# A mixture-of-experts layer: expert outputs summed in HBM by adding scatters, and each expert pair run in four stages over a longer stretch

## What was changed

Pair outputs no longer go to rows of their own in HBM. A buffer of one row for each token, zeroed beforehand, takes them: for each pair GpSimd issues two indirect transfers that add `ye`'s rows into it, first those of one expert, then, when these have landed, those of the other; a slot without a token gets an index past the bound and is left out. `ye` is written again when both have landed. After the last pair five ordinary loads bring the sums of all 16 tiles; VectorE adds one tile of sums with one operation and does all the gating. The pairs have four stages instead of three, the turning of the gathered rows being one by itself, and their places go through units 12 and 13 as well. In the last two tiles VectorE multiplies by sigma and adds straight from the bank. Some VectorE, GpSimd and TensorE operations of the first layer norm and of the routing change their place in the order.

```diff
-    ye_dram = nc.dram_tensor("expert_rows", (E * CAP + P, H), F32, kind="Internal").ap()
+    sums_dram = nc.dram_tensor("expert_sums", (B * T, H), F32, kind="Internal").ap()
...
+        sum_at = ([scr[:, k * H:(k + 1) * H] for k in range(8)] + [scd[:, k * H:(k + 1) * H] for k in range(4)]
+                  + [scr[:, k * H:(k + 1) * H] for k in range(8, 11)] + [scd[:, 4 * H:5 * H]])
...
-        LAST_ON_DVE = (3, 7, 11, 12, 13, 14, 15)
-        LAST_ON_POOL = [i for i in range(NT) if i not in LAST_ON_DVE]
-        ORDER_OUT = (0, 3, 1, 2, 4, 7, 5, 6, 8, 9, 11, 10, 12, 13, 14, 15)
+        JOINS = {(2, 2): (0, 1, 2, 3), (2, 3): (4, 5), (3, 0): (6, 7, 8), (3, 1): (9, 10, 11, 12), (3, 2): (13, 14, 15)}
+        GATES = {(2, 3): (0, 1, 2, 3), (3, 1): (4, 5), (3, 2): (6, 7, 8, 9)}
+        JOINED_FIRST = 12
...
-        PLACES = [(u, k) for u in range(PAIRS_FROM[0], MERGE) for k in range(2 * PARTS[UNITS[u][0]] + GT)
+        PLACES = [(u, k) for u in range(PAIRS_FROM[0], MERGE + 2) for k in range(2 * PARTS[UNITS[u][0]] + GT)
                   if (u, k) >= PAIRS_FROM]
-        STAGES = 3 * NP + 1
+        STAGES = 4 * NP
         stages_at = {}
         for s in range(STAGES):
-            stages_at.setdefault(PLACES[s * len(PLACES) // STAGES], []).append(divmod(s - 1, 3))
+            stages_at.setdefault(PLACES[s * len(PLACES) // STAGES], []).append(divmod(s, 4))
...
+        FOUR_FROM = tile(len(PARTS) - 1, 2, 0)
+        LAST_TAKEN = tile(len(PARTS) - 1, NG - 1, 0)
         def taken(p, g, m):
             n = tile(p, g, m)
-            return (ytmp + [xg, ye])[n % 4] if p == len(PARTS) - 1 else ytmp[n % 2]
+            return (ytmp + [xg, ye])[n % 4] if n >= FOUR_FROM else ytmp[n % 2]
...
-                sp.dma_start(ye_dram[E * CAP:E * CAP + P, :], ye[:, :]).then_inc(zero_sent, 16)
+                for i in range(NT):
+                    sp.dma_start(sums_dram[i * P:(i + 1) * P, :], ye[:, :]).then_inc(zero_sent, 16)
                 sp.wait_ge(hot_used, 2 * NG)
                 sp.wait_ge(slotw_ok, 1)
                 load_gate_up(0)
                 load_down(0)
-                sp.wait_ge(zero_sent, 16)
-                sp.sem_inc(ye_free, 1)
                 for j in range(NP):
                     if j + 1 < NP:
                         sp.wait_ge(eg_full, j + 1)
                         load_gate_up(j + 1)
                         sp.wait_ge(ey_full, j + 1)
                         load_down(j + 1)
-                    if NP // 2 + 1 <= j < NP // 2 + 4:
+                    if NP // 2 - 1 <= j < NP // 2 + 2:
                         sp.wait_ge(wlo_ok, splits(3, 0))
-                        load_shared(sp, 3, (j - NP // 2 - 1,))
-                    sp.wait_ge(ye_ok, j + 1)
-                    sp.dma_start(ye_dram[j * P:(j + 1) * P, :], ye[:, :]).then_inc(ye_sent, 16)
-                    sp.wait_ge(ye_sent, 16 * (j + 1))
-                    sp.sem_inc(ye_free, 1)
-                for i in ORDER_OUT:
-                    if i in LAST_ON_DVE:
-                        sp.wait_ge(final_ok, LAST_ON_DVE.index(i) + 1)
-                    else:
-                        sp.wait_ge(y_used, LAST_ON_POOL.index(i) + 1)
+                        load_shared(sp, 3, (j - NP // 2 + 1,))
+                sp.wait_ge(added, 32 * NP)
+                for k, (i, n) in enumerate(((0, 4), (4, 4), (8, 4), (12, 3), (15, 1))):
+                    at = sums_dram[i * P:(i + n) * P, :].rearrange("(i p) h -> p i h", p=P)
+                    w, lo = (scd, 0) if i == 8 else (scd, 4 * H) if i == 15 else (scr, 8 * H if i == 12 else i * H)
+                    sp.dma_start(w[:, lo:lo + n * H].rearrange("p (i h) -> p i h", h=H), at).then_inc(y_in[k], 16)
+                for i in range(NT):
+                    sp.wait_ge(final_ok, i + 1)
                     sp.dma_start(out_rows[:, i, :], xres[:, i, :]).then_inc(out_done, 16)
                 sp.wait_ge(out_done, 16 * NT)
...
+                first_rstd(4)
                 for t in range(STEPS):
                     if t < NT:
                         mixed_rstd(t)
                     if 0 <= t - 5 < NT:
                         out_rstd(t - 5)
                     if t == 0:
-                        first_rstd(4)
...
-                pool.wait_ge(tab_ok, 1)
-                for j in range(NP):
+                pool.wait_ge(tab_ok, 2)
+                def add_rows(j):
+                    pool.wait_ge(ye_ok, j + 1)
+                    for e in range(2):
+                        if j or e:
+                            pool.wait_ge(added, 16 * (2 * j + e))
+                        n = (e + 1) * CAP
+                        gp.indirect_dma_start(sums_dram[:, :], bass.IndirectOffsetOnAxis(slot_to[0:n, e, j:j + 1], axis=0),
+                                              ye[0:n, :], None, bounds_check=B * T - 1, oob_is_err=False,
+                                              compute_op=ALU.add).then_inc(added, 16)
+                def fetch_rows(j):
                     if j:
                         pool.wait_ge(et_full, 2 * j - 1)
                     gp.indirect_dma_start(xg[:, :], None, h2_dram[:, :],
                                           bass.IndirectOffsetOnAxis(slot_tok[:, j:j + 1], axis=0)).then_inc(xg_in, 16)
-                pool.wait_ge(ey_full, NP)
-                pool.wait_ge(ye_free, NP + 1)
-                def close(i):
-                    pool.wait_ge(y_read, i + 1)
-                    pool.wait_ge(x_acc, tile(len(PARTS) - 1, 0, i) - FIRST_TAKEN + 1)
-                    gp.tensor_tensor(xres[:, i, :], xres[:, i, :], gate_b[:, i // BT, :], ALU.mult).then_inc(y_used, 1)
-                for i in range(NT):
-                    if i >= NY:
-                        pool.wait_ge(y_read, i - NY + 1)
-                    for k in range(TOP_K):
-                        gp.indirect_dma_start(yg[i % NY][:, k, :], None, ye_dram[:, :],
-                                              bass.IndirectOffsetOnAxis(y_idx[:, i, k:k + 1], axis=0),
-                                              bounds_check=E * CAP + P - 1, oob_is_err=False).then_inc(y_in[i % NY], 16)
-                    if 0 <= i - 6 < len(LAST_ON_POOL):
-                        close(LAST_ON_POOL[i - 6])
-                for i in LAST_ON_POOL[NT - 6:]:
-                    close(i)
+                fetch_rows(0)
+                fetch_rows(1)
+                pool.wait_ge(zero_sent, 16 * NT)
+                for j in range(NP):
+                    if j + 2 < NP:
+                        fetch_rows(j + 2)
+                    add_rows(j)
...
                 def pair_out(j):
                     act.wait_ge(ey_full, j + 1)
-                    act.wait_ge(ye_free, j + 1)
                     if j == 0:
-                        act.wait_ge(tab_ok, 2)
+                        act.wait_ge(tab_ok, 3)
+                        act.wait_ge(zero_sent, 16 * NT)
+                    else:
+                        act.wait_ge(added, 32 * j)
                     a.activation(ye[:, :], eyB[:, :], ACT.Copy, scale=slot_w[:, j:j + 1]).then_inc(ye_ok, 1)
...
                 def take_tile(p, g, m):
-                    n, i, late = tile(p, g, m), g * GT + m, p == len(PARTS) - 1
+                    n, i = tile(p, g, m), g * GT + m
+                    if n >= LAST_TAKEN:
+                        return
                     act.wait_ge(d_full[m % 2], n // 2 + 1)
-                    held = n - FIRST_TAKEN - (4 if late and n >= tile(p, 0, 2) else 2) + 1
-                    if late and n < tile(p, 1, 0):
-                        act.wait_ge(ye_free, NP + 1)
+                    held = n - FIRST_TAKEN - (4 if n >= FOUR_FROM + 2 else 2) + 1
+                    if n == FOUR_FROM + 2:
+                        act.wait_ge(added, 32 * NP)
...
+                first_rows(HB + 2)
+                first_rows(HB + 3)
...
+                    if n >= LAST_TAKEN:
+                        dve.wait_ge(d_full[m % 2], n // 2 + 1)
+                        dve.wait_ge(y_read, i + 1)
+                        v.scalar_tensor_tensor(xres[:, i, :], dB[m % 2][:, :], sigma[:, i:i + 1], xres[:, i, :],
+                                               ALU.mult, ALU.add).then_inc(d_used[m % 2], 1)
+                        return
                     dve.wait_ge(d_used[m % 2], n // 2 + 2)
                     if p == 0:
                         dve.wait_ge(xs_ok, i + 1)
                     before = tile(p - 1, g, m) - FIRST_TAKEN + 1
-                    if p and before > 0:
+                    if p == len(PARTS) - 1 and i >= JOINED_FIRST:
+                        dve.wait_ge(y_read, i + 1)
+                    elif p and before > 0:
                         dve.wait_ge(x_acc, before)
-                    if p == len(PARTS) - 1 and join_first(g, m):
+                    v.tensor_tensor(xres[:, i, :], taken(p, g, m)[:, :], xres[:, i, :], ALU.add).then_inc(x_acc, 1)
+                def last_gate(i):
+                    n = tile(len(PARTS) - 1, 0, i)
```

(139 more changed lines are left out.)

## The program it belongs to

```python
probs = softmax(x @ Wr); topw, topi = top_k(probs, 4); topw /= topw.sum(-1)
shared = silu(x @ Wsg) * (x @ Wsu) @ Wsd          # 1408 wide
shared = shared * sigmoid(x @ Wse)
pos = rank of the token within its expert         # capacity 64
xe = zeros(E, CAP, h).at[sel, pos].add(x[tok] * valid)
ye = (silu(xe @ Wg) * (xe @ Wu)) @ Wd             # 352 wide, per expert
out = shared.at[tok].add(ye[sel, pos] * w * valid)
x = x + gb * out
```

## Baseline

| what | value |
|---|---|
| median of 3 runs | 750.3 us (747.75 to 751.67) |
| profiled execution | 753.79 us, span 751.6 us |
| PE busy | 685.0 us (91%) |
| DVE busy | 401.0 us (53%) |
| ACT busy | 296.5 us (39%) |
| POOL busy | 223.0 us (30%) |
| mean granted TensorE clock | 0.971 of full speed |
| HBM read, written | 110.83 MB, 12.85 MB |

### Profiler output for the unedited kernel

The page is one execution under the profiler, slowest core; times in us unless marked ns, Lnnn a source line. Parts: engine busy times, 40 slices in busy tenths (PEclk is TensorE's granted clock), DMA queues, the critical chain, the costliest instruction groups (busy, mean ns, idle before and its releaser), DMA issues.

```text
span 751.6 us, 9183 instructions
## 1 busy us (share of the span) xinstructions
PE 685.0 (91%) x3297; PEld 476.0 (63%) x3297; DVE 401.0 (53%) x735; ACT 296.5 (39%) x565; POOL 223.0 (30%) x217
## 2 busy tenths in 40 slices
PE   4798888999998799999999999999998999998894
PEld 3565656777666567886665655565564566686673
DVE  3758759678588857762224222122122133688897
ACT  3434785665746623323225333133232143323311
POOL 1254464745436200001000001001000002788883
PEclk9789998999999999999999999999999999999998
DMA  8750000000131004007777877767988772666664
GB/s 270 258 197 0 1 15 28 15 29 15 42 134 63 14 1 140 1 1 258 269 284 291 321 277 263 272 248 284 310 303 302 267 267 80 181 173 193 210 189 147
DMA packets 48328, 124.27 MB, mean 165 GB/s; under 512 B 6152, under 2 KB 10268, under 8 KB 48284
## 3 DMA queue, kind: packets, MB, share of 16 engines
q1 hardware_dynamic: 41884, 102.72, 38.4%
q0 software_dynamic: 6400, 20.98, 9.9%
HBM read 110.83 MB, written 12.85 MB: 165 GB/s over the span
## 4 chain that ended last, share of the span: by engine, by line
PE 37%; DVE 10%; DMA 9%; issue 7%; ACT 3%; POOL 2%; SPq 1%; DVEq 0%; POOLq 0%; ACTq 0%
PE bank L1663 14%; PE bank L1718 9%; PE bank L1675 7%; PE bank L1735 5%; DMA expert_rows<-ye 4%; DMA egu<-in_L_ffn_Wu_dram 3%; DVE egu L1361 2%; ACT xsH L851 1%; DVE prod L1207 1%; DMA xg<-h_rows,slot_tok 1%; DVE ed L1361 1%; DVE egu L1362 1%; PE bank L1706 1%; PE bank L1766 1%; ACT prodH L865 1%
## 5 line engine op out<-in xcount | busy, mean ns | idle before, releaser
L1663 PE MATMUL bank<-xsH,wguH 128*128 128x512 f32 x352 | 144.1, 409 | 7.4 <-issue 2.9
L1663 PE MATMUL bank<-xsL,wguH 128*128 128x512 f32 x352 | 138.3, 393 | 0.0
L1663 PE MATMUL bank<-xsH,wguL 128*128 128x512 f32 x352 | 138.0, 392 | 0.0
L668 POOL DMA_INDIRECT xg<-h_rows,slot_tok x16 | 15.4, 962 | 334.6 <-PE bank L1706 242.1
L1718 PE MATMUL bank<-egu,xeT 128*64 128x352 f32 x512 | 82.6, 477 | 8.9 <-DMA egu<-in_L_ffn_Wu_dram 8.8
L1663 PEld LDWEIGHTS bank<-xsH,wguH 128*128 128x128 f32 x352 | 66.7, 189 | 33.7 <-issue 15.1
L1675 PE MATMUL bank<-wdH,prodH 128*128 128x512 f32 x176 | 74.2, 421 | 12.1 <-DVE prodL L1209 9.6
L865 ACT ACTIVATE prodH<-prod 128x512 fp32r<-128x512 f32 x38 | 24.0, 631 | 140.3 <-DVE prod L1207 133.9
L1663 PEld LDWEIGHTS bank<-xsL,wguH 128*128 128x128 f32 x352 | 66.4, 189 | 14.7
L1663 PEld LDWEIGHTS bank<-xsH,wguL 128*128 128x128 f32 x352 | 66.6, 189 | 12.9 <-issue 0.7
L1207 DVE TENSOR_TENSOR prod<-bank,silu 128x512 f32<-128x512 f32 x38 | 26.2, 688 | 83.3 <-PE bank L1663 60.2
(11 more groups left out here) (225 smaller groups left out, 1117.5 us busy)
## 6 DMA issues: line engine op xcount, KB each, us to landing
egu<-in_L_ffn_Wg_dram SPq DMA_DIRECT2D x32, 704.0 KB
egu<-in_L_ffn_Wu_dram SPq DMA_DIRECT2D x32, 704.0 KB
ed<-in_L_ffn_Wd_dram SPq DMA_DIRECT2D x32, 512.0 KB, 6.1
h2T<-in_L_wmod_dram SPq DMA_DIRECT2D x6, 1024.0 KB, 9.1
ed<-in_L_ffn_Wd_dram SPq DMA_DIRECT2D x32, 192.0 KB, 7.3
expert_rows<-ye SPq DMA_DIRECT2D x17, 256.0 KB, 8.1
h_rows<-ho SPq DMA_DIRECT2D x16, 256.0 KB, 2.0
out_dram<-xres SPq DMA_DIRECT2D x16, 256.0 KB
```

The lines of the kernel that those rows point to most:

```text
L1663: ins = mm.matmul(bk[:, :], l[f][:, w, c, :], r[:, c, :], start=(k == 0), stop=(k == 3 * C - 1))
```

## Timing with the edit

Change in run time: -3.0%.

The changed kernel takes 727.99 us (median of 4 runs, 725.32 to 728.79) against 750.03 us before (747.75 to 751.67); the ratio is 0.9702, 95% interval 0.9665 to 0.9739. That is 22 us faster, where 12 were forecast. The profiled spans are 727.0 and 751.6 us; the profiled execution of the kernel before took 753.79 us, some 4 us above its median, so differences between the two profiles add up to a little more than 22 us.

What follows compares the result with a forecast made beforehand. TensorE was taken to bound the kernel where the change acts, so only its gaps and what follows its last matmul could be won: 7 + 3 + 3 - 1 = 12 us, so 738 us, range 726 to 760.

Steps and rivals of the forecast that it cites:

- The weight wait: While the expert pairs run, TensorE waits 8.8 us for expert weights; 7 us of it would be taken back.
- the longer stretch: Spreading pairs over two more 28.6 us units gives each about 3.6 us more, near 20.7 us, for the same weight bytes.
- The rival of the prediction: In the pairs, adding scatters at 7.1 us each delay ScalarE's ye write, holding up TensorE: about 790 us; slower 0.22.
- The joins: Last four units: one-operation joins, no row gathers and gating on VectorE take back 3 of 5.7 us waiting for prodL.
- The end: After the last matmul: sums are there early and VectorE adds the last tile straight from the bank, about 3 us.
- The costs: Chained scatter pair behind one ye buffer, the table's five extra operations and five loads of sums: 1 us left for them.

## Review

### Why the prediction was right on the side and short by 10 us

The forecast was 738 us, 12 less than before; measured were 728, 22 less. Three causes of similar size made the kernel faster, and each, put into the kernel before by itself, gave its share. With SyncE freed from the stores of pair outputs alone the time fell by 9.2 us (750.0 to 740.8, ratio 0.9888). With two of the three additions of each join left out it fell by 7.5 us (747.5 to 740.0, ratio 0.988; that kernel leaves three of a token's four expert rows out of its result). With the reordering of the first layer norm and the routing alone it fell by 6.9 us (749.95 to 743.1, ratio 0.992). The product of the three ratios is 0.969; the change measured 0.9702. Each ratio is known to 0.3 to 0.6%, so that the product comes so close is partly luck, and what the change won at the end and paid in the pairs isn't in it.

- **The weight wait: right size, wrong cause.** TensorE waited 8.8 us for expert weights, and I took back 7 because two more units would give each pair 3.6 us more, 20.7 in all, for the same weights. All 8.8 went, at a pair every 19.4 us (the 28.6 us that I took for a unit held gaps of the joins; without them units 12 to 14 last 24.9 each). But with the pairs at their old pace the wait also fell to 1.1 us once SyncE no longer waited for each store to land before it issued the next loads. In the kernel before, SyncE's wait at the store outlasted the product that frees the weights' place 10 times in 15. With the pairs at the old pace in the changed kernel, where SyncE has no such store, the wait was 1.1 us, and 2.9 with a second buffer for the pair's output; so at most 2.9 of the 8.8 us are a matter of pace. The step that failed is the reading of a late load as a lack of transfer time; the queue that issues it was standing at something else.
- **What the longer stretch does buy.** With the old placing in the changed kernel the time was 734.8 us (0.9807): ScalarE waited 52.9 us for the adding scatters instead of 21.3, and TensorE 6.5 us ahead of the gate and up products, whose input is the copy of turned rows that ScalarE makes behind that wait. With a second buffer for the pair's output at the same placing ScalarE waited 2.1 us and TensorE's 6.5 us were gone; the time, 729.7 us (0.9753), fits that but is too scattered to show it. Most of what the stretch buys is room for two chained scatters behind one buffer. The rival of the prediction, a chain of scatters that overruns the pair, was thus a real mechanism, priced too dear by far: it put the time at 790 us with 7.1 us for each landing, while in the changed kernel scatters and gathers each landed in a median of 5.7 us, and of the 21.3 us that ScalarE waited 1.0 us is left as TensorE's wait ahead of the gate and up products.
- **The joins: right mechanism, term too small.** I took back 3 of 5.7 us that TensorE waited for prodL, which VectorE prepares behind the joins. With one addition in place of three, units 12 to 14 took 74.6 us instead of 82.4: the joins made 7.7 us of gaps there (6.4 to 6.7 against two other runs with the old joins, where these units took 81.0 and 81.3). The waits of the kernel before from 640 us on were 5.7 us for prodL, 2.5 for prod and 0.8 for ytmp (ScalarE's scaled tile); I had counted one row of three, and halved it.
- **The end: won and given back.** I expected 3 us, because the last sums are there early and VectorE adds the last tile straight from the bank. After the start of the last matmul the kernel before needed 751.6 - 742.4 = 9.2 us and the changed one 727.0 - 721.0 = 6.0, these 3 us. But VectorE's gates and joins stand ahead of the add that frees the bank; TensorE waits 3.2 us, and the next matmuls run at about half the clock. Unit 15 became only 34.5 - 32.4 = 2.1 us shorter. With eight gates given back to GpSimd the wait for the bank vanished and a wait of 2.7 us for prodL took its place.
- **The reordering left out.** The forecast had no term for the moved operations of the layer norm and the routing. They gave 6.9 us by themselves. In the traces of the two kernels 2.6 us are won by the first silu, where TensorE's 3.2 us wait for xhat went, and 3.9 up to the end of the routing, where a wait of 2.9 us went. These two parts weren't run apart.
- **The costs.** I left 1 us. TensorE's waits in the pairs' stretch that remain are 2.1 us for the first fetched rows (1.3 before) and 1.8 us of three small ones. The price of the scatters may be higher: at the old placing the stretch from the routing to unit 12 took 326.3 us with plain stores issued by ScalarE, and 330.1 with adding scatters and two buffers. That is one trace of each, and no run settles it.

What stays open: the fourth stage of a pair by itself wasn't tried, and whether a second buffer would also serve the longer stretch wasn't either.

### What to carry to other kernels

Before a late load is put down to bandwidth, look at what the issuing queue itself waited for last: here the wait for a store's landing on SyncE was paid by the next load. Add up all the waits that one busy engine causes in a stretch, not the largest row. An operation that frees a bank or a buffer belongs ahead of those that nobody waits for.

### What the runs showed of the hardware

GpSimd's multiplications stretch VectorE's operations: with eight gates given back to GpSimd, beside them VectorE's prodL took 1.65 us instead of 0.69 and a join 1.77, while prod, with one operand in a bank, kept 0.68. The Trainium skill, "SBUF — State Buffer", section "SBUF: two separate sides", says that the two engines share a port pair which one instruction holds to its end, also where a VectorE operation with two SBUF inputs meets a GpSimd operation that reads SBUF; this trace agrees. Work given to GpSimd here is partly paid by VectorE.

An adding scatter cost GpSimd 1.56 us of issue, where a gather of 128 rows took 1.01; both landed in 5.7 us (medians). At the faster pace of the old placing the median landing rose to 6.9 us for the scatters and 7.2 for the gathers.

After the wait of 3.2 us TensorE's clock fell to its lower level. Windows of the changed kernel (after the bounds and the length: the busy time of PE, PEld, DVE, ACT and POOL, then the granted clock, the DMA share and GB/s):

```profile
712.00:715.40 3.40, 0.23 (x2) 0.00 (x0) 3.40 (x7) 0.00 (x0) 0.00 (x0) 1.00 0.50 186
715.40:719.00 3.60, 3.59 (x9) 2.83 (x10) 0.61 (x1) 0.00 (x0) 0.00 (x0) 0.53 0.31 116
719.00:721.40 2.40, 2.37 (x11) 1.62 (x9) 2.03 (x4) 0.00 (x0) 0.00 (x0) 1.00 0.00 0
```

The granted clock is 0.53 for 3.6 us, about 1.2 of 2.4 GHz; matmuls started 0.43 us apart instead of 0.23. The first nine starts span 718.92 - 715.41 = 3.5 us, where 8 x 0.23 = 1.8 would do, so the short wait cost some 1.7 us beyond itself.
